# Pairwise interactions and a three-layer MLP on one core: weights loaded earlier, W2 split later, last sums moved into layer 1

## What was changed

W1 and W2 get a semaphore each and are issued by SyncE before the last chunk's last fill of `xe`, once the items that use the pair matrices under them are done (item 27; z's loads still wait for item 40). The pieces are now W1's halves at items 38 and 43 and z0's halves at 53 and 58; W2 becomes a piece behind z1's, after the last product. TensorE starts layer 1's first two outputs as soon as the banks for them are free, with the banks renumbered (`t_bank`), and does the last sums and the last chunk's `turn_nat` behind them, then layer 1's other two outputs. The last chunk's nat rows are copied and stored accordingly later. The last layer's matmuls wait for one half of the last hidden layer at a time. In the first chunk the fifth four is transposed at item 10 instead of 13.

```diff
--- before.py
+++ after.py
@@ -153,7 +153,7 @@
 
 
 FOUR_AT = (-10, -7, -4, 1, 9, 17, 27, 40)
-FIRST_FOUR_AT = (-1, -1, 2, 5, 13, 16, 27, 38)
+FIRST_FOUR_AT = (-1, -1, 2, 5, 10, 16, 27, 38)
 
 
 K_FIRST = 5
@@ -170,7 +170,14 @@
 
 
 
-PIECE_ITEMS = (47, 50, 53, 56, 59)
+
+PIECE_ITEMS = (38, 43, 53, 58)
+W2_PIECE = len(PIECE_ITEMS) + 1
+
+
+def wide_piece(w):
+
+    return len(PIECE_ITEMS) - 1 + w + (w >= 2)
 
 
 def placed(table, first_table, g):
@@ -229,7 +236,7 @@
 
 def nat_rows_at(g):
 
-    return [c for c in range(CHUNKS) if g == (c * N_ITEMS + 60 if c == CHUNKS - 1 else (c + 1) * N_ITEMS + 14)]
+    return [c for c in range(CHUNKS - 1) if g == (c + 1) * N_ITEMS + 14]
 
 
 def stores_of_block(n):
@@ -309,8 +316,13 @@
         mlp_phase.close()
 
 
-        mlp_steps = -(-(2 * (4 * H1 + 4 * H2) + (WIDES + 2) * Z_ROWS * WIDE) // (2 * K_STEPS * P)) * K_STEPS
-        mlp_items = 1 + max(j for j in range(N_ITEMS) for step in steps_of(j) if K_PLACE[step] < mlp_steps)
+        def items_before(size):
+            steps = -(-size // (2 * K_STEPS * P)) * K_STEPS
+            return 1 + max(j for j in range(N_ITEMS) for step in steps_of(j) if K_PLACE[step] < steps)
+
+        hi_and_w = 2 * (4 * H1 + 4 * H2) + 2 * Z_ROWS * WIDE
+        w_items = items_before(hi_and_w)
+        mlp_items = items_before(hi_and_w + WIDES * Z_ROWS * WIDE)
 
         t_ps = ctx.enter_context(nc.psum_tensor("t_ps", [P, T_SLOTS, 2, 2, CHUNK], F32))
         x_ps = ctx.enter_context(nc.psum_tensor("x_ps", [P, 2, CHUNK], F32))
@@ -341,7 +353,8 @@
         selector_zeroed = sem("selector_zeroed")
         constants = sem("constants")
         small_loaded = sem("small_loaded")
-        w_loaded = sem("w_loaded")
+        w1_loaded = sem("w1_loaded")
+        w2_loaded = sem("w2_loaded")
         z_loaded = [sem(f"z_loaded{w}") for w in range(WIDES)]
         mlp_hi_made = sem("mlp_hi_made")
         mlp_lo_made = sem("mlp_lo_made")
@@ -356,10 +369,10 @@
         y_stored = sem("y_stored")
 
         mlp_pieces = [tuple(t[:, rows, :] for t in (w1_raw, w1_hi, w1_lo)) for rows in (slice(0, 2), slice(2, 4))]
-        mlp_pieces += [(w2_raw[:], w2_hi[:], w2_lo[:])]
         mlp_pieces += [tuple(t[:, 0, blocks, :] for t in (z_raw, z_hi, z_lo)) for blocks in (slice(0, 2), slice(2, 4))]
-        mlp_pieces += [(z_raw[:, w], z_hi[:, w % 2], z_lo[:, w]) for w in range(1, WIDES)]
-        assert len(mlp_pieces) == len(PIECE_ITEMS) + WIDES - 1
+        mlp_pieces += [(z_raw[:, 1], z_hi[:, 1], z_lo[:, 1]), (w2_raw[:], w2_hi[:], w2_lo[:])]
+        mlp_pieces += [(z_raw[:, w], z_hi[:, w % 2], z_lo[:, w]) for w in range(2, WIDES)]
+        assert len(mlp_pieces) == len(PIECE_ITEMS) + WIDES
 
         def k_part(tensors, n):
             first = 8 * n % K_STEPS
@@ -372,6 +385,8 @@
             return z_ps[:].rearrange("p (s n) -> p s n", s=2)
 
         def t_bank(n):
+
+            n = (n + 2 * (TOTAL % T_SLOTS)) % (2 * T_SLOTS)
             return t_ps[:, n // 2, n % 2].rearrange("p s n -> p (s n)")
 
         block = ctx.enter_context(nc.Block())
@@ -441,21 +456,22 @@
             store_dense()
             for c in range(CHUNKS):
                 for p in range(1, FOURS // 2):
+                    if c == CHUNKS - 1 and p == 3:
+                        sp.wait_ge(t_done, c * N_ITEMS + w_items)
+                        sp.dma_start(w1_raw[:], w1.rearrange("(k p) n -> p k n", p=P)).then_inc(w1_loaded, 16)
+                        sp.dma_start(w2_raw[:], w2.rearrange("(k p) n -> p k n", p=P)).then_inc(w2_loaded, 16)
                     fill_xe(c, p)
                     if p == 1 and c:
                         store_nat(c - 1)
                 for b in range(BLOCKS):
                     if b and c + 1 < CHUNKS:
                         fill_xe(c + 1, 0)
-                    if b and c == CHUNKS - 1:
-                        store_nat(c)
                     finish_block(c, b)
                     if c == CHUNKS - 1 and b == 0:
                         sp.wait_ge(t_done, c * N_ITEMS + mlp_items)
-                        sp.dma_start(w1_raw[:], w1.rearrange("(k p) n -> p k n", p=P)).then_inc(w_loaded, 16)
-                        sp.dma_start(w2_raw[:], w2.rearrange("(k p) n -> p k n", p=P)).then_inc(w_loaded, 16)
                         for w in range(WIDES - 1):
                             load_z(w)
+            store_nat(CHUNKS - 1)
             load_z(WIDES - 1)
             sp.wait_ge(y_made, 1)
             sp.dma_start(out.rearrange("(c n) o -> c (n o)", c=WIDES), y_sb[0:97:32, :]).then_inc(y_stored, 16)
@@ -586,14 +602,10 @@
                     turns += 1
                 for u in units_at(g):
                     sum_unit(u)
-            for u in range(max(u for g in range(TOTAL) for u in units_at(g)) + 1, CHUNKS * UNITS):
-                sum_unit(u)
-
-            pe.wait_ge(small_loaded, 48)
-
-            def layer1(c):
-                pe.wait_ge(mlp_lo_made, len(PIECE_ITEMS) + c)
-                for m in range(H1 // P):
+
+            def layer1(c, outs):
+                pe.wait_ge(mlp_lo_made, wide_piece(c) + 1)
+                for m in outs:
                     if c:
                         pe.wait_ge(h1_made, (c - 1) * 4 + m + 1)
                     out_cols = slice(m * P, (m + 1) * P)
@@ -606,6 +618,8 @@
                     last.then_inc(l1_done, 1)
 
             def layer2(c):
+                if c == 0:
+                    pe.wait_ge(mlp_lo_made, W2_PIECE + 1)
                 pe.wait_ge(h1_lo_made, (c + 1) * 4)
                 for m in range(H2 // P):
                     if c:
@@ -619,14 +633,22 @@
                                          start=False, stop=(k == H1 // P - 1))
                     last.then_inc(l2_done, 1)
 
-            layer1(0)
+
+            pe.wait_ge(products_done, TOTAL - T_SLOTS + 1)
+            layer1(0, (0, 1))
+            for u in range(max(u for g in range(TOTAL) for u in units_at(g)) + 1, CHUNKS * UNITS):
+                sum_unit(u)
+            turn_nat(CHUNKS - 1, fours)
+            pe.wait_ge(products_done, TOTAL)
+            layer1(0, (2, 3))
             for c in range(WIDES):
                 if c + 1 < WIDES:
-                    layer1(c + 1)
+                    layer1(c + 1, range(H1 // P))
                 layer2(c)
-            pe.wait_ge(h2_made, WIDES * 2)
             pe.wait_ge(z_copied, CHUNKS * BLOCKS)
+            pe.wait_ge(small_loaded, 48)
             for k in range(H2 // P):
+                pe.wait_ge(h2_made, WIDES * 2 - H2 // P + k + 1)
                 for c in range(WIDES):
                     last = pe.matmul(z_ps[32 * c:32 * c + 1, :], w3_sb[:, k:k + 1], h2_sb[:, c, k, :],
                                      start=(k == 0), stop=(k == H2 // P - 1), skip_group_check=True)
@@ -683,12 +705,14 @@
 
             def round_piece(n):
                 if n == 0:
-                    act.wait_ge(w_loaded, 32)
-                c = max(n - len(PIECE_ITEMS) + 1, 0)
-                if n == len(PIECE_ITEMS) - 2 or c:
-                    act.wait_ge(z_loaded[c], 16)
-                if c >= 2:
-                    act.wait_ge(l1_done, (c - 1) * 4)
+                    act.wait_ge(w1_loaded, 16)
+                if n == W2_PIECE:
+                    act.wait_ge(w2_loaded, 16)
+                for c in range(WIDES):
+                    if n == (wide_piece(c) if c else wide_piece(0) - 1):
+                        act.wait_ge(z_loaded[c], 16)
+                    if n == wide_piece(c) and c >= 2:
+                        act.wait_ge(l1_done, (c - 1) * 4)
                 raw, hi, _ = mlp_pieces[n]
                 act.activation(hi, raw, ACT.Copy).then_inc(mlp_hi_made, 1)
 
@@ -711,6 +735,7 @@
                 if g - (CHUNKS - 1) * N_ITEMS in PIECE_ITEMS:
                     round_piece(PIECE_ITEMS.index(g - (CHUNKS - 1) * N_ITEMS))
             take_block(CHUNKS * BLOCKS - 1)
+            take_nat(CHUNKS - 1)
 
             act.wait_ge(small_loaded, 48)
 
@@ -730,11 +755,12 @@
                     act.activation(h2_sb[:, c, m, :], t_bank(4 + m), ACT.Relu,
                                    bias=b2_sb[:, m:m + 1]).then_inc(h2_made, 1)
 
-            round_piece(len(PIECE_ITEMS))
+            round_piece(wide_piece(1))
+            round_piece(W2_PIECE)
             hidden1(0)
             for c in range(WIDES):
                 if c + 2 < WIDES:
-                    round_piece(len(PIECE_ITEMS) + c + 1)
+                    round_piece(wide_piece(c + 2))
                 if c + 1 < WIDES:
                     hidden1(c + 1)
                 hidden2(c)
@@ -821,11 +847,12 @@
                     dve.tensor_tensor(h1_lo[:, c % 2, m, :], h1_raw[:, c % 2, m, :], h1_hi[:, c % 2, m, :].bitcast(F32), op=ALU.subtract)\
                        .then_inc(h1_lo_made, 1)
 
-            split_piece(len(PIECE_ITEMS))
+            split_piece(wide_piece(1))
+            split_piece(W2_PIECE)
             for c in range(WIDES):
                 hidden1(c)
                 if c + 2 < WIDES:
```

(2 more changed lines are left out.)

## The computation

```python
# 32 embedding fields of 64 floats, batch 2048
e = jnp.stack([tbl_f[ids[:, f]] for f in range(32)], axis=1)
row, col = np.triu_indices(32, k=1)                      # 496 pairs
z = jnp.einsum('bni,oni,bno->bn', e[:, row], kernel, e[:, col])   # kernel (64, 496, 64)
h = jnp.concatenate([z, dense_ctx], axis=1)              # (2048, 512)
h = jnp.maximum(h @ W_top1 + b_top1, 0.0)                # W_top1 (512, 512)
h = jnp.maximum(h @ W_top2 + b_top2, 0.0)                # W_top2 (512, 256)
y = h @ W_top3                                           # W_top3 (256, 1)
```

## The kernel as it stood

| what | value |
|---|---|
| median of 3 runs | 771.21 us (770.03 to 772.54) |
| profiled execution, its own time | 769.04 us |
| its span | 767.2 us |
| TensorE busy | 714.3 us (93%) |
| VectorE busy | 650.0 us (85%) |
| ScalarE busy | 513.6 us (67%) |
| GpSimd busy | 492.4 us (64%) |
| W1 and W2, issue to landing | 6.2 to 8.6 us |
| transposes of the last nat sums, TensorE | 0.4 us |
| layer 1's first matmul | at 696.04 us of the span |

### Its profile

One profiled execution on the slowest core, in us unless ns is written; L12 is line 12 of the kernel. 1 busy time (PEld: TensorE's weight loads), 2 busy tenths in 40 slices (PEclk: granted clock), 3 DMA queues, 4 the chain that ended last, 5 costly groups with the idle time before them and its releaser, 6 DMA issues.

```text
span 767.2 us, 20656 instructions
## 1 busy us (share of the span) xinstructions
PE 714.3 (93%) x7552; PEld 468.2 (61%) x7552; DVE 650.0 (85%) x604; ACT 513.6 (67%) x3297; POOL 492.4 (64%) x518
## 2 busy tenths in 40 slices
PE   0368999999999999999899999999999999979998
PEld 0245666666666666666566665666566666656885
DVE  3677999999999999999799999999999999985411
ACT  6557676877677866877486857775877676675542
POOL 6777777777777777777777777777777777000000
PEclk9969999999999999999999999999999999999999
DMA  7742122222222222222221232122222222352000
GB/s 224 245 102 54 29 69 61 68 49 70 55 68 55 70 55 64 59 68 56 63 60 29 68 86 65 28 69 66 66 48 68 55 68 55 96 194 69 0 1 1
DMA packets 48574, 53.29 MB, mean 69 GB/s; under 512 B 14740, under 2 KB 35604, under 8 KB 48472
## 3 DMA queue, kind: packets, MB, share of 16 engines
q1 hardware_dynamic: 32088, 35.16, 16.1%
q0 software_dynamic: 16384, 16.81, 10.5%
HBM read 31.07 MB, written 4.20 MB: 46 GB/s over the span
## 4 chain that ended last, share of the span: by engine, by line
POOL 50%; PE 29%; issue 17%; DMA 2%; DVE 2%; ACT 1%; POOLq 0%; SPq 0%; DVEq 0%
POOL landing L490 36%; POOL nat L490 14%; PE t_ps L551 10%; PE z_ps L563 6%; PE t_ps L541 3%; PE t_ps L602 2%; PE t_ps L603 2%; PE t_ps L604 2%; PE x_ps L518 1%; DMA w_raw<-w 1%; DVE product L797 1%; PE t_ps L618 1%; PE t_ps L616 1%; PE t_ps L617 1%; DMA landing<-tbl,ids_sb 1%
## 5 line engine op out<-in xcount | busy, mean ns | idle before, releaser
L797 DVE TENSOR_TENSOR product<-t_ps,xt 128x1024 f32<-128x1024 f32 x368 | 432.7, 1216 | 29.8 <-PE t_ps L551 29.6
L490 POOL DMA_INDIRECT landing<-tbl,ids_sb x384 | 370.3, 964 | 117.0 <-issue 117.0
L668 ACT ACTIVATE product<-product 128x64 f32<-128x64 f32 x1536 | 368.6, 245 | 72.2 <-DVE product L797 72.2
L668 ACT ACTIVATION_READ_ACCUMULATOR product<-product 128x1 f32 x1536 | 292.3, 190 | 0.0
L551 PE MATMUL t_ps<-x_hi,k_hi 64*128 64x256 f32 x1600 | 249.9, 308 | 11.5 <-DVE x_lo L763 8.0
L551 PEld LDWEIGHTS t_ps<-x_hi,k_hi 64*128 64x128 f32 x1600 | 154.0, 187 | 160.0 <-DVE product L797 110.9
L551 PE MATMUL t_ps<-x_hi,k_lo 64*128 64x256 f32 x1600 | 228.6, 281 | 0.0
L551 PE MATMUL t_ps<-x_lo,k_hi 64*128 64x256 f32 x1600 | 228.2, 280 | 0.0
L563 PE MATMUL z_ps<-product,selector 128*32 128x512 f32 x1600 | 215.1, 610 | 0.9 <-DVE product L797 0.9
L551 PEld LDWEIGHTS t_ps<-x_hi,k_lo 64*128 64x128 f32 x1600 | 155.2, 189 | 2.2
L551 PEld LDWEIGHTS t_ps<-x_lo,k_hi 64*128 64x128 f32 x1600 | 154.9, 188 | 0.0
(11 more groups left out here) (48 smaller groups left out, 393.9 us busy)
## 6 DMA issues: line engine op xcount, KB each, us to landing
xe<-xt SPq DMA_DIRECT2D x128, 64.0 KB
xe<-xt SPq DMA_DIRECT2D x64, 128.0 KB
k_raw<-kern SPq DMA_DIRECT2D x15, 512.0 KB, 4.4
landing<-tbl,ids_sb POOLq DMA_INDIRECT x384
z_raw<-z_scratch SPq DMA_DIRECT2D x4, 1024.0 KB, 11.7
nat<-tbl,ids_sb POOLq DMA_INDIRECT x128, 2.4
z_scratch<-z_stage SPq DMA_DIRECT2D x8, 256.0 KB
z_scratch<-z_stage SPq DMA_DIRECT2D x32, 36.0 KB
```

The lines of the kernel that those rows point to most:

```text
L490: pool.indirect_dma_start(out=to[:, t, a, :], out_offset=None, in_=tables[f][:, :], in_offset=bass.IndirectOffsetOnAxis(ap=ids_sb[:, c * T ...
L668: last = act.activation(place, place, ACT.Copy, accum_out=z_nat[:, c % 2, t, row:row + 1])
L797: dve.tensor_tensor(out, t, x, op=ALU.mult).then_inc(products_done, 1)
```

## Forecast, written ahead of the run

GpSimd's gathers bound it up to the last chunk; behind that, the chain sat on late weights for 8.6 us. Savings 2.9 + 1.2 + 1.2 + 0.9 less 2.4 make 3.8 us: 771.2 to 767.4 us, range 764.8 to 770.0.

## Measured

New time over old: 0.995, so faster.

| kernel | median us | runs (range) |
|---|---|---|
| before | 770.33 | 6 (767.70 to 772.54) |
| after | 765.83 | 6 (762.36 to 767.96) |

The ratio is 0.995, with a 95% interval of 0.9926 to 0.9973: faster, by 4.5 us between the medians (2.1 to 5.7 us by the interval). The profiled execution of after took 766.9 us, its span is 764.9 us.

The account below looks back on a forecast made before the run.

Parts of the forecast that it names:

- The step that had half of the cause: Before layer 1: weights issued late, behind small copies; loading them at item 27 removes VectorE's 2.9 us idle before W1's split.
- W2's split out of the items: Before layer 1: splitting W2 behind the last product takes 1.2 us of VectorE's work out of the stretch.
- z's split ahead of the last product, and the sums behind layer 1's first outputs: Around layer 1's start: z0 split before the last product saves 1.2 us; sums and transpose inside layer 1 give back 2.4 us.
- The tail: Last layer: half of its 1.94 us runs while the last ReLU is still under way, saving 0.9 us.
- The first chunk: First chunk: earlier transposes return about 0.3 us at most, since GpSimd's gathers waited for a product only once.
- The way to a slower kernel: Layer 1: moved sums and transpose hold ScalarE's copies, second batch waits 5 us for z1, about 772.4 us; slower: chance 0.05.

## Afterwards

### Why the prediction was right, and where one step had only half of the cause

The forecast was 767.4 us from 771.2 us, 3.8 us saved; measured were 4.5 us (770.33 to 765.83 us, ratio 0.995, 0.9926 to 0.9973). Outcome and range hold. Of the 1.6 us between 767.4 and 765.83 us, 0.9 us are the starting point, which more runs put at 770.33 us, and 0.7 us the saving.

**The main cause of the gain** is that VectorE is no longer stalled at W1's first piece: 3.27 of the 4.64 us by which the time from the last four's transposes to the copy of y fell. Before, ScalarE stood 6.62 us at one semaphore count that only the second of two weight loads completed. W1 had been issued at 666.07 us and landed 6.2 us later, near 672.3 us; W2, issued at 666.61 us, landed near 675.2 us, and only then was W1 rounded. VectorE ran out of other work and idled 2.95 us. Two remedies were tried alone on the kernel before. With the weights loaded earlier, and still one semaphore for both, that time fell from 104.46 to 101.19 us, by 3.27 us, and the median from 769.34 to 766.8 us. With a semaphore for each weight, and the loads as late as ever, it fell to 102.04 us, by 2.42 us, and the median from 769.41 to 766.23 us.

**The step that had half of the cause**: the prediction said that the weights come too late because they are issued behind the small copies, and that loading at item 27 removes the stall. That is true, and the size was nearly so: 2.9 us forecast for VectorE's wait, 3.27 us measured. What it missed is the joint wait: with the issue as late as before, a semaphore for each weight already takes 2.42 of the 3.27 us, so most of the stall was the time between the landing of W1, which was needed, and that of W2, which was not. The change has both remedies. With its loads and W1's pieces put back late, and each weight keeping its semaphore, it took 100.70 us against 99.82 us, and of the 0.95 us by which layer 1 then started later only 0.44 us were waits for W1. The diff showed the second semaphore, and the trace of before had the two landings, 6.2 and 8.6 us behind their issue; the prediction used only the longer, with the issue time of W2. The Trainium skill, "DMA: Bandwidth & Descriptors", section "Why a DMA increments its semaphore by 16 and not by 1", advises one semaphore for each load in flight, because a shared count does not say which load it counts; here the count of 32 was safe, since it stood for both, and its cost was time, 2.42 us. The same page's "Rules for kernel authors" has it that a DMA is issued early and its semaphore awaited late; the trace agrees, with 3.27 us for the earlier issue as long as the wait was a joint one.

**What the prediction left out**: pieces of W1 at items 38 and 43, which the early load makes possible, also fill a wait of VectorE for TensorE. That product waited 0.42 us in the kernel before; with W1's first split in its place 0.51 us of the split came free. No term of the forecast had it.

**W2's split out of the items**: 1.2 us forecast, 1.12 us measured (30.09 to 31.21 us from the transposes to layer 1 when it was put back). VectorE was busy 10.00 of 10.00 us in three windows running, so a split there costs its own length; behind the last product it held up nothing, since TensorE was busy for all of the 28.00 us from 700 to 728 us in the changed kernel.

**z's split ahead of the last product, and the sums behind layer 1's first outputs**: forecast as 1.2 us won and 2.4 us lost, that is 1.2 us net lost. The loss measured 2.29 us, between layer 1's first matmul and layer 2's last (65.16 to 67.45 us). The win was not measured alone; as what is left it is about 1.2 us. Layer 1 starts 2.80 us sooner than with the early load alone (30.09 against 32.89 us), of which 1.12 us are W2's split and 0.51 us the filled wait; the other 1.17 us fit the one product, 1.13 us of VectorE's time, that now comes behind z's split. So this part lost about 1.1 us net, nearly as forecast. With the sums put back in front of layer 1, and z's split left ahead of the last product, the total was the same to 0.03 us (99.79 against 99.82 us): TensorE must wait about 1.8 us for VectorE there in either order, for the last product or for the last split of z. The seeming overlap moves a wait and fills none. With the sums in front, z's split could go back behind the last product, and one more product of 1.13 us then would stand ahead of layer 1. By these rows layer 1 would start at about 30.09 + 1.13 = 31.2 us and the rest take 67.45 us, together about 1.1 us less than either; that is an estimate, and no run tried it.

**The tail**: 0.9 us forecast, 0.85 us measured. From layer 2's last matmul to the copy of y it was 3.13 us before (761.20 to 764.33 us) and 2.28 us after (759.75 to 762.03 us). The prediction had TensorE without a gap from layer 1 on before; it had one, 0.78 us ahead of the last layer for the last ReLU, and this is what the halved wait took away. All parts together, 3.27 + 0.51 + 1.12 + 1.17 + 0.85 - 2.29 us, give the 4.6 us; the sum closes by its making, as the 1.17 us are a remainder.

**The first chunk**: at most 0.3 us forecast for the earlier transposes at item 10. Nothing was seen. The last four's transposes follow GpSimd's busy time in the gathers, whichever item is used:

| kernel | four at item | 384 gathers busy us | transposes at us | difference |
|---|---|---|---|---|
| before | 13 | 370.3 | 659.87 | 289.6 |
| early load alone | 13 | 369.9 | 659.32 | 289.4 |
| two semaphores alone | 13 | 370.8 | 660.08 | 289.3 |
| after | 10 | 372.7 | 662.21 | 289.5 |
| loads late again | 10 | 371.5 | 660.79 | 289.3 |
| sums in front | 10 | 369.7 | 658.92 | 289.2 |
| W2 in the items | 10 | 371.5 | 661.78 | 290.3 |

In six of the seven rows the difference is the same to 0.4 us; why it is 0.8 us larger in the last stays open. If anything was won in the first chunk, it is gone by the last gathers. The table also shows that the gathers alone move the end by up to 3 us from one profile to another, as much as the parts of this change; why one run's gathers take longer stays open.

**The way to a slower kernel** (z1's split late, and the second batch waiting 5 us) came near and did not happen. In the changed kernel the split of z1 ended at 704.94 us, and the second batch's first matmul started at 705.58 us. Some 0.6 us of room were left, and TensorE was busy for 28.00 of 28.00 us from 700 to 728 us.

### What to carry to other kernels

When an engine waits for a load, look at which of the loads behind its semaphore it needs first, and at the landing time of each: a joint count for two loads can cost up to the distance between them, and splitting it may bring most of what an earlier issue would (here 2.42 of 3.27 us). When a load comes early enough, look also for waits elsewhere that its work can fill. Once the engine that sets a stretch is busy without a gap, only work taken off it, or moved behind what the next stage needs, shortens the stretch; here, sums moved about on TensorE only changed what its wait was for. Where a producer with a noisy pace runs ahead of the change, compare from the last event it gates and not by the span.

### What the runs showed that had not been expected

In the last 100 us, TensorE's granted clock fell in two of the seven profiled kernels, behind waits of 2.7 and 1.7 us, to the lower of its two levels. In the kernel before, the windows around the stall read:

```profile
673.00:676.00 3.00, 2.99 (x36) 1.64 (x32) 0.37 (x1) 0.77 (x1) 0.00 (x0) 1.00 1.04 382
676.00:679.00 3.00, 0.27 (x2) 0.27 (x4) 2.68 (x3) 3.00 (x25) 0.00 (x0) 0.93 1.04 386
679.00:682.00 3.00, 3.00 (x24) 2.70 (x26) 2.85 (x3) 3.00 (x20) 0.00 (x0) 0.50 0.67 246
682.00:685.00 3.00, 2.85 (x36) 1.67 (x36) 3.00 (x4) 3.00 (x20) 0.00 (x0) 1.00 0.02 6
```

TensorE had been idle for 2.7 us, and worked at 0.50, that is 1.2 of 2.4 GHz, from 679 to 682 us. It cost nothing there, because VectorE, busy 2.85 of 3.00 us, set the pace: its next operations behind the stall started at the same distances, to 0.01 us, as in the kernel that differs from it only in the two semaphores, where the clock read 1.00. With W2's split back in the items the same fall came behind a wait of 1.74 us, at the start of layer 1, where TensorE sets the pace, and the part from layer 1 to the copy of y took 71.29 us against 69.73 us. The changed kernel and the one with its loads put back late have the same wait of 1.74 us at the same place and kept 1.00, so the fall is not a matter of the wait alone; what decides it stays open. The Trainium skill, "TensorE: Matmul & The Clock Gate", section "Part 1: The HAM clock gate (the "warmup" mystery)", states that the throttled state is the default, that activity releases it, and that there are two levels; the windows at 0.50 and 1.00 agree with the two levels.
